# A gate row made later at three batch borders, and a row transpose moved behind the first expert's first chunk pair

**Profiler page.** How to read it: one execution, slowest core, us unless ns; L and a number is a source line. 1 busy time by engine, 2 the same in 40 slices (tenths; PEclk the granted TensorE clock), 3 DMA queues, 4 the chain that set the end, 5 groups by cost and what they waited for, 6 DMA issues and landing times.

```text
span 1032.7 us, 14581 instructions
## 1 busy us (share of the span) xinstructions
PE 1012.3 (98%) x4716; PEld 838.5 (81%) x4716; DVE 702.3 (68%) x961; ACT 608.4 (59%) x1084; POOL 499.0 (48%) x422
## 2 busy tenths in 40 slices
PE   8999999999999999999999999999999999999997
PEld 6788887888887888887888888778888888888885
DVE  4786478578577578577568576867766777676773
ACT  3336563356463355453345456477888878888874
POOL 0073346455356364366383678623444534444534
PEclk9999999999999999999999999999999999999999
DMA  6630021312251302252301134689999999999983
GB/s 219 230 84 0 22 72 62 123 38 76 64 192 62 132 29 64 72 194 72 123 31 51 62 127 159 214 266 233 272 243 252 285 253 266 275 237 283 258 231 41
DMA packets 181785, 154.12 MB, mean 149 GB/s; under 512 B 94936, under 2 KB 145624, under 8 KB 180456
## 3 DMA queue, kind: packets, MB, share of 16 engines
q1 hardware_dynamic: 171336, 126.19, 41.6%
q0 software_dynamic: 10400, 27.31, 10.4%
HBM read 112.27 MB, written 41.21 MB: 149 GB/s over the span
## 4 chain that ended last, share of the span: by engine, by line
PE 82%; DVE 4%; ACT 2%; issue 2%; DMA 0%; SPq 0%; POOL 0%; POOLq 0%; ACTq 0%; DVEq 0%
PE ps L1339 22%; PE ps L1341 22%; PE ps L1340 22%; PE ps L1555 10%; PE ps L1561 5%; DVE xr_part L947 1%; DVE xT_lo L761 1%; ACT wu_hi L557 1%; DVE pT_lo L761 1%; DMA xrow<-xk_slots 0%; ACT relu L714 0%; DVE xr_part L944 0%; ACT hsq L720 0%; SPq L481 0%; ACT relu L710 0%
## 5 line engine op out<-in xcount | busy, mean ns | idle before, releaser
L1300 POOL TENSOR_TENSOR h_lo<-hsq,h_hi 128x512 fp32r<-128x512 f32 x64 | 83.1, 1299 | 192.6 <-ACT hsq L720 192.6
L1555 PE MATMUL ps<-xe,wu_hi 128*128 128x512 f32 x512 | 173.7, 397 | 1.5 <-DVE wu_lo L761 1.2
L761 DVE TENSOR_TENSOR wu_lo<-w_raw,wu_hi 128x1024 fp32r<-128x1024 f32 x128 | 152.4, 1221 | 12.7 <-ACT wu_hi L557 12.7
L599 ACT ACTIVATE ps<-prob_t 32x256 f32<-32x256 f32 x356 | 134.8, 379 | 22.3 <-DVE prob_t L997 18.0
L557 ACT ACTIVATE wu_hi<-w_raw 128x1024 fp32r<-128x1024 f32 x128 | 130.2, 1051 | 0.0
L1561 PE MATMUL ps<-xe,wu_lo 128*128 128x256 f32 x512 | 123.0, 281 | 0.0
L633 ACT ACTIVATE prob<-ps,neg_max 128x1024 f32<-128x1024 f32 x32 | 35.7, 1117 | 139.0 <-DVE neg_max L990 139.0
L1561 PEld LDWEIGHTS ps<-xe,wu_lo 128*128 128x128 f32 x512 | 96.8, 189 | 10.6
L1555 PEld LDWEIGHTS ps<-xe,wu_hi 128*128 128x128 f32 x512 | 88.8, 188 | 15.0 <-DVE wu_lo L761 1.7
L1339 PE MATMUL ps<-wu_hi,h_hi 128*128 128x512 f32 x256 | 100.3, 392 | 0.5
L1339 PE MATMUL ps<-v_hi,pT_hi 128*128 128x512 f32 x256 | 100.1, 391 | 0.0
(11 more groups left out here) (196 smaller groups left out, 2350.6 us busy)
## 6 DMA issues: line engine op xcount, KB each, us to landing
w_raw<-in_L_cond_w_key SPq DMA_DIRECT2D x64, 512.0 KB, 7.4
w_raw<-in_L_cond_w_value SPq DMA_DIRECT2D x64, 512.0 KB, 5.8
g_row<-gate_slots SPq DMA_DIRECT2D x16, 514.0 KB, 5.4
x<-in_x SPq DMA_DIRECT2D x4, 2048.0 KB, 9.7
out<-x SPq DMA_DIRECT2D x4, 2048.0 KB, 8.1
xrow<-xk_slots SPq DMA_DIRECT2D x64, 128.0 KB, 6.0
gate_rows<-xr SPq DMA_DIRECT2D x25, 256.0 KB, 2.0
xr<-gate_rows SPq DMA_DIRECT2D x100, 64.0 KB, 2.0
```

Of the source, the lines that this page charges most:

```text
L599: op = nc.scalar.activation(out, in_, ACT.Copy)
L761: tt(out, in_, hi_part.bitcast(F32), ALU.subtract).then_inc(done, 1)
L1300: tt(h_lo[:, 2 * g:2 * g + 2, :].rearrange("p f n -> p (f n)"), hsq[:, g % 2, :], h_hi[:, 2 * g:2 * g + 2, :].rearrange("p f n -> p (f n)" ...
L1555: return nc.tensor.matmul(both, wu_hi[:, g, at:at + P], xe[:, c, :, :].rearrange("p k n -> p (k n)"), start=start, stop=stop)
```

**Starting point.**

| what | value |
|---|---|
| median of 3 runs | 1032.17 us (1030.9 to 1032.56) |
| profiled execution, its own time | 1034.49 us |
| its span | 1032.7 us, mean granted clock 0.996 |
| PE busy | 1012.3 us, 98% |
| DVE busy | 702.3 us, 68% |
| ACT busy | 608.4 us, 59% |
| POOL busy | 499.0 us, 48% |
| share of PE in the chain that ended last | 82% |

**Computes.**

```python
# layer 0, x is (4, 1024, 512)
Q2 = x @ Wq2 + bq2;  K2 = x @ Wk2 + bk2;  V = concat([cond rows, x]) @ Wv + bv
A = softmax(Q2 @ K2.T * s) - alpha * softmax(Q1 @ K1.T * s)   # Q1, K1 from cond
x = x + A @ V
# layer 1
dx = previous_row(x) - x
xk = x + dx * time_maa_k;  xr = x + dx * time_maa_r
h = square(relu(expert_in @ w_key[e]));  y = h @ w_value[e]   # 256 slots per expert, filled from xk
r = sigmoid(xr @ w_recept.T)                                   # the gate
x = x + r * y
```

**Modification.** At the end of a batch that has a successor DVE no longer makes its gate row there. It makes the same row in the next batch, after that batch's z tiles have been split and the gate tile before it has been transposed and split, and ahead of the first reduction of the scores. That is so at three borders. In the experts' part, the transpose of the second expert's rows moves from ahead of the first expert's `hidden` on DVE to behind its first sum and the split of weight unit 4.

```diff
@@ vector engine, batch(b), before the query tiles
                 else:
                     gate_transpose(J * b - LAG)
                     gate_split(J * b - LAG)
+                    shifted_rows(J * b + 1 - LAG)
                 for i in range(J):
@@ vector engine, batch(b), end of a query tile
-                    if ends(b, i):
-                        shifted_rows(s + 2 - LAG)
@@ vector engine, the experts
             for u in range(1, KU):
                 unit_split(0, u)
-            row_blocks(1)
 
             def hidden(e, first):
                 for g in range(KU):
...
                     unit_split(e, KU + g)
+                    if first and g == 0:
+                        row_blocks(1)
```

**After the run.** Change in run time: -0.88%.

| | before | after |
|---|---|---|
| median of 4 runs each | 1031.54 us (1030.53 to 1032.56) | 1021.88 us (1021.3 to 1024.24) |
| ratio, 95% interval | | 0.9912 (0.9898 to 0.9926) |
| profiled execution, its own time | 1034.49 us | 1024.24 us |
| its span | 1032.7 us | 1022.5 us |
| PE busy, share of the span | 1012.3 us, 98% | 1009.2 us, 99% |

By the ratio the kernel became 0.88% faster, some 9.1 us (7.6 to 10.5 by the interval); the two medians differ by 9.7 us.

What follows compares the result with a forecast made beforehand. The prediction took PE, busy for 98% of the span, to bound the kernel. It took 5.3 + 1.2 = 6.5 us off 1032.17, giving 1025.7 us, with a range from 1024.2 to 1028.6 us.

Steps and rivals of the forecast that it cites:

- both waits: PE's waits for low parts: of the next batch's x, 5.3 us, and of a weight at the second expert's start, 1.2 us.
- PE bounds the kernel and feels every wait: Whole kernel: PE is busy for 98% of the span, and nearly every wait it has left costs time.
- Without the gate row the splits of x end over 2 us before the last values product: Batch borders: without the 4.7 us gate row on DVE, the splits should end early enough to remove all three waits.
- The three border waits: PE waiting for the low parts of the next batch's x, 1.8 us at each border; 5.3 us off in all.
- The gate row takes nearer 2.5 than 4.7 us at its new place: Next batch, before the first reduction: POOL idle, row nearer 2.5 us, reduction about 0.7 us later, at no cost.
- its wait of 1.2 us: Second expert's start: PE's wait for a weight's low part goes; sums about 3 us earlier, PE gains 1.2 us and little more.
- The level: The starting time from which the forecast subtracted its gains: 1032.17 us.
- the two terms: The gains subtracted: 5.3 us at the three borders and 1.2 us at the second expert's start, 6.5 us together.
- The slower way: Three borders: moved row still takes 4.7 us, 2.9 us beyond idle time falls on PE; 1034.4 us; chance of slower 0.03.

**Why the prediction was wrong: both waits went, and both were worth more than the table of waits says.**

The main cause of the gain is that PE no longer stands at the three batch borders, where it waited for the low parts of the next batch's x behind a gate row on DVE. With the three gate rows moved alone the kernel took 1025.21 us beside 1030.87, 5.6 us (4.1 to 7.0) of the whole 9.1 us; with the transpose of the second expert's rows moved alone it took 1028.48 us, 2.3 us (1.3 to 3.2). Each part does its own work: the two add up to 7.9 us, inside the interval of the whole (7.6 to 10.5), and the two profiles account for 3 x 2.0 us and 2.7 us, 8.7 us in all.

- **PE bounds the kernel and feels every wait.** Right: its share in the chain that ended last went from 82% to 88%, and what it no longer waits for came off the time.
- **Without the gate row the splits of x end over 2 us before the last values product, and the border waits go whole.** Right: they end 2.9 us ahead of it at the second border, and matmuls run through at all three.
- **The three border waits are worth 5.3 us.** Too small, by 0.7 us. The figure was the sum of the idle times in the table of waits, 1.8 us each. Idle time there begins where the last matmul's recorded 0.39 us end, and that matmul overlaps a next one that should have started after 0.23 us. From start to start the gap was 2.13 us, and the step behind it 0.34; a border is worth 2.0 us, and from batch to batch the first z matmuls moved from 157.67 to 155.63 us apart.
- **The gate row takes nearer 2.5 than 4.7 us at its new place, delays the reduction of the scores by about 0.7 us, and that costs nothing.** Right: its three operations take 0.69, 0.69 and 1.12 us with POOL idle, where they took 0.91, 1.67 and 2.02 us beside POOL's products. The Trainium skill, SBUF — State Buffer, section "Who interferes with whom", says that a VectorE (DVE) instruction with two SBUF inputs contends with a GpSimd (POOL) instruction that reads SBUF; the longer operations of this trace agree. Counted from the matmul of the scores that waits for the last z part, the reduction starts 0.6 us later (4.32 us behind it instead of 3.74), and PE shows no wait for that.
- **In the first expert PE loses its wait of 1.2 us and little more, as its own products end only 1.4 us before.** This is the step that failed most: it lost 2.7 us. The prediction saw that DVE's sums of `hidden` would come about 3 us earlier (counted from the expert's first matmul, the first came 3.5 and the second 2.9 us earlier) and that PE had a wait of 1.2 us at the end of the chain. It took that wait for the whole price. But PE's own products were late themselves: ACT and POOL hung on the sums too, and POOL's low parts of h came late for three of the four chunk pairs. That made three steps of 0.47 to 0.51 us in the output product, each followed by one of 0.34, 1.1 us in all; and the named wait was a step of 1.61 us, 1.5 us over the rule with the restart. None of the three has a row in the table of waits, since most of a stall of a quarter of a microsecond hides in the recorded length of an overlapping matmul. The Trainium skill, Perfetto Trace Analysis, says at its head that matmul busy time is a bad measure because matmuls are pipelined; this trace shows the same for the idle time beside it, with 1.22 us shown where 1.5 us were lost.
- **The level.** The forecast subtracted from 1032.17 us, the median of three runs; the median of the kernel before was 1031.54 us over four and 1030.87 us over 21 later runs. That is another 0.6 to 1.3 us of the 3.8 us between forecast and result; 2.2 us are the 0.7 and the 1.5 us by which the two terms were too small, and what is left is inside the spread of single runs. A part of that spread seems to arise at the start: in the traces of the five kernels the first z matmul stands between 26.2 and 29.1 us, before anything that was changed.
- **The slower way**, in which the moved row falls on PE through a late reduction, did not come: the row took 2.6 us and not 4.7, and PE has no wait there.

**What to carry to other kernels.**

Where one engine is busy for 98% of the span, read its stalls from start to start, against the ordinary step of the same instruction, and not from idle times: the matmuls here, recorded 0.39 us long and 0.23 us apart, hid stalls of a quarter of a microsecond from the table of waits and showed one of 1.90 us as 1.74. When an operation that waits for a DMA holds up an engine that works through its program in order, follow everything that hangs on what stands behind it, on all engines, for as long as the chain takes to catch up; the wait that the table names is only the last link. Work that no one needs for 20 us belongs where its engine is idle, and a DVE operation on two operands in SBUF best where POOL is idle too.

**What the runs showed of the hardware.**

In the profiled execution of the kernel before, TensorE's granted clock was 0.52 from 489.0 to 492.5 us, and 1.00 from 485 to 489 and from 493 to 495 us: it ran at 1.2 GHz for some 3.4 us, 1.5 us after PE had taken up its work again behind the third border gap. Eight steps took 0.42 us in place of 0.23, some 1.5 us lost. In the three traces that have such gaps there are eight of them, each of 2.13 to 2.16 us from start to start, and the low clock followed one. That one was the longest, 2.16 us where the seven others were 2.13, but one case does not show that the 0.03 us made the difference; the cause stays open. The difference of two single profiles, 10.2 us here, is therefore less sure than the places that are compared within them.

DVE's operations on two operands in SBUF took up to 2.4 times as long beside POOL's (1.67 against 0.69 us), so that the same row of 128 by 512 cost 4.7 us at one place and 2.6 us at another. In the trace of before, the second of a row's three operations ran 29 times: the 18 that no two-operand operation of POOL overlapped took 0.69 to 0.71 us, the 11 that one overlapped 0.80 to 1.67 us.
